# Final normalisation of a mixture-of-experts layer: roots in pairs, shifts on VectorE, late gathers between the roots

### Which function is being tuned?

```python
def _layernorm(x, axis=-1, eps=1e-05):
    m = jnp.mean(x, axis=axis, keepdims=True)
    v = jnp.var(x, axis=axis, keepdims=True)
    return (x - m) / jnp.sqrt(v + eps)
...
h = jax.nn.relu(jnp.einsum('ecd,ehd->ech', de, fc1_w) + fc1_b)
eo = jnp.einsum('ech,ehd->ecd', h, fc2_w) + fc2_b
gathered = eo.reshape(E * cap, Dm)[flat_idx]
out = jnp.sum(gathered * (gates * w)[:, :, None], axis=1)
...
x = _layernorm(x + out, axis=-1)
```

### Which lines change?

`root` handles two groups at once and leaves the shift out; VectorE computes the shift of the two groups in one operation (`shift`), one block after the statistics of the second. The normalisations stand one block later, the last two groups' together. The four gathers of the second late unit stand ahead of the four roots; before, they stood behind the second, fourth, sixth and seventh of eight.

```diff
-        minus_half = sb("minus_half", [P, 4])
+        minus_half = sb("minus_half", [P, 2, 4])
...
-    APPLY_SLOT = 7
+    APPLY_SLOT = 8
...
             def normalise(g):
 
-                act.wait_ge(s["fshift_done"], g + 1)
+                act.wait_ge(s["fshift_done"], g // 2 + 1)
...
-                        if 0 <= slot - APPLY_SLOT < GROUPS:
+                        if 0 <= slot - APPLY_SLOT < GROUPS - 1:
                             normalise(slot - APPLY_SLOT)
+                        if slot - APPLY_SLOT == GROUPS - 2:
+                            normalise(GROUPS - 1)
...
+            def shift(k):
+
+                g = slice(2 * k, 2 * k + 2)
+                dve.wait_ge(s["frstd_done"], k + 1)
+                dve.scalar_tensor_tensor(fshift[:, g, :], fmean[:, g, :, 0], -1.0, frstd[:, g, :], ALU.mult, ALU.mult)\
+                   .then_inc(s["fshift_done"], 1)
+
             def normalise_last(g):
 
-                dve.wait_ge(s["fshift_done"], g + 1)
+                dve.wait_ge(s["fshift_done"], g // 2 + 1)
...
-                        if 0 <= slot - STAT_SLOT - 1 < GROUPS:
-                            normalise_last(slot - STAT_SLOT - 1)
+                        at = slot - STAT_SLOT - 2
+                        if at in range(0, GROUPS, 2):
+                            shift(at // 2)
+                        if 0 <= at < GROUPS - 1:
+                            normalise_last(at)
+                        if at == GROUPS - 2:
+                            normalise_last(GROUPS - 1)
...
-            def root(g):
-
-                hold(pool, s["fmean_done"], GROUP * (g + 1), v["pool_held"])
+            def root(k):
+
+                g = slice(2 * k, 2 * k + 2)
+                hold(pool, s["fmean_done"], 2 * GROUP * (k + 1), v["pool_held"])
                 pool.tensor_scalar(fvar[:, g, :], fmean[:, g, :, 1], EPS, None, ALU.add).then_inc(s["fstep"], 1)
-                pool.tensor_scalar(fshift[:, g, :], fmean[:, g, :, 0], -1.0, None, ALU.mult).then_inc(s["fstep"], 1)
-                pool.wait_ge(s["fstep"], 2 * g + 1)
-                pool.tensor_tensor(frstd[:, g, :], fvar[:, g, :], minus_half[:, :], ALU.pow).then_inc(s["frstd_done"], 1)
-                pool.wait_ge(s["fstep"], 2 * g + 2)
-                pool.wait_ge(s["frstd_done"], g + 1)
-                pool.tensor_tensor(fshift[:, g, :], fshift[:, g, :], frstd[:, g, :], ALU.mult)\
-                    .then_inc(s["fshift_done"], 1)
+                pool.wait_ge(s["fstep"], k + 1)
+                pool.tensor_tensor(frstd[:, g, :], fvar[:, g, :], minus_half[:, :, :], ALU.pow).then_inc(s["frstd_done"], 1)
...
-            for g in range(GROUPS):
-                root(g)
-                if g in (1, 3, 5, 6):
-                    gather_late(1, ((1, 3, 5, 6).index(g),))
+            for k in range(GROUPS // 2):
+                gather_late(1, (k,))
+                root(k)
```

More of the change, by code:

```diff
@@ L1591, in late_root @@
                 pool.wait_ge(s["lstep"], 2 * n + 1)
-                pool.tensor_tensor(lrstd[:, n, :], lvar[:, n, :], minus_half[:, 0:UM], ALU.pow).then_inc(s["lrstd_done"], 1)
+                pool.tensor_tensor(lrstd[:, n, :], lvar[:, n, :], minus_half[:, 0, :], ALU.pow).then_inc(s["lrstd_done"], 1)
                 pool.wait_ge(s["lstep"], 2 * n + 2)
@@ L1605, in save_late @@
                         .then_inc(s["late_saved"], 16)
-            pool.memset(minus_half[:, :], -0.5).then_inc(s["half_set"], 1)
+            pool.memset(minus_half[:, :, :], -0.5).then_inc(s["half_set"], 1)
             pool.wait_ge(s["half_set"], 1)
```

### What does the profiler show before the change?

One profiled execution on the slowest core, in us unless ns is written; L12 is line 12 of the kernel. 1 busy time (PEld: TensorE's weight loads), 2 busy tenths in 40 slices (PEclk: granted clock), 3 DMA queues, 4 the chain that ended last, 5 costly groups with the idle time before them and its releaser, 6 DMA issues.

```text
span 794.1 us, 16845 instructions
## 1 busy us (share of the span) xinstructions
PE 734.0 (92%) x5407; PEld 655.6 (83%) x5407; DVE 536.0 (67%) x1390; ACT 348.5 (44%) x723; POOL 487.8 (61%) x558
## 2 busy tenths in 40 slices
PE   4999999999999999985799999999999999999950
PEld 2788888888888888775699999999999999999940
DVE  7567787787878787887485656657556565653761
ACT  4444434444444344541153544535444452545752
POOL 4457878787878787575365534445544345553865
PEclk9999999999999999997699999999999999999985
DMA  7314431222222221421405352343524134332941
GB/s 239 109 48 96 104 90 54 66 66 67 66 62 65 57 61 47 128 82 46 160 27 159 47 139 44 94 103 54 159 36 144 39 72 133 55 47 35 316 161 51
DMA packets 56307, 72.10 MB, mean 91 GB/s; under 512 B 7870, under 2 KB 47550, under 8 KB 54336
## 3 DMA queue, kind: packets, MB, share of 16 engines
q1 hardware_dynamic: 41792, 53.60, 21.5%
q0 software_dynamic: 14464, 17.87, 12.7%
HBM read 49.24 MB, written 22.22 MB: 90 GB/s over the span
## 4 chain that ended last, share of the span: by engine, by line
PE 80%; POOL 5%; DVE 5%; issue 3%; DMA 3%; ACT 2%; SPq 1%; POOLq 0%; DVEq 0%; ACTq 0%
PE ps_h L1342 7%; PE ps_h L1343 7%; PE ps_h L1344 7%; PE ps_out L1342 7%; PE ps_out L1344 7%; PE ps_out L1343 7%; PE ps_o L565 6%; PE ps_mix L543 3%; PE ps_mix L541 3%; PE ps_mix L542 3%; PE ps_mix L681 3%; PE ps_t L598 2%; PE ps_o L571 2%; PE ps_y L541 2%; PE ps_y L543 2%
## 5 line engine op out<-in xcount | busy, mean ns | idle before, releaser
L1564 POOL DMA_INDIRECT acc_rows<-rows_out,acc_at_u x56 | 92.0, 1643 | 141.6 <-ACT rows_out L1309 128.8
L1342 PE MATMUL ps_out<-w_hi,h_hi 128*128 128x256 f32 x512 | 144.4, 282 | 3.3 <-DVE h_lo L1429 3.3
L1285 ACT ACTIVATE hidden<-ps_h,b_all 128x512 f32<-128x512 f32 x128 | 87.6, 686 | 135.5 <-PE ps_h L1344 110.2
L1344 PE MATMUL ps_out<-w_hi,h_lo 128*128 128x256 f32 x512 | 144.6, 282 | 0.0
L1343 PE MATMUL ps_out<-w_lo,h_hi 128*128 128x256 f32 x512 | 144.6, 282 | 0.0
L1427 DVE CAST h_hi<-hidden 128x512 fp32r<-128x512 f32 x112 | 50.4, 450 | 113.6 <-ACT hidden L1285 113.1
L1342 PEld LDWEIGHTS ps_out<-w_hi,h_hi 128*128 128x128 f32 x512 | 97.2, 190 | 9.5 <-DVE h_lo L1429 4.0
L1342 PE MATMUL ps_h<-xg_hi,w_hi 128*128 128x512 f32 x256 | 103.3, 404 | 1.4 <-DVE xg_lo L1419 1.4
L1429 DVE TENSOR_TENSOR h_lo<-hidden,h_hi 128x512 fp32r<-128x512 f32 x128 | 89.3, 697 | 19.0 <-ACT hidden L1285 15.2
L1343 PE MATMUL ps_h<-xg_lo,w_hi 128*128 128x512 f32 x256 | 101.5, 396 | 0.0
L1343 PEld LDWEIGHTS ps_out<-w_lo,h_hi 128*128 128x128 f32 x512 | 97.1, 190 | 5.1
(11 more groups left out here) (213 smaller groups left out, 1723.9 us busy)
## 6 DMA issues: line engine op xcount, KB each, us to landing
landing<-in_w1T SPq DMA_DIRECT2D x7, 1024.0 KB, 4.8
landing<-in_w SPq DMA_DIRECT2D x7, 1024.0 KB, 7.3
xt_raw<-in_xT SPq DMA_DIRECT2D x32, 128.0 KB, 4.6
x_tok<-in_xk SPq DMA_DIRECT2D x32, 128.0 KB, 2.1
x_again<-in_xT SPq DMA_DIRECT2D x32, 128.0 KB, 2.8
acc_rows<-x SPq DMA_DIRECT2D x32, 128.0 KB
x_rows<-x SPq DMA_DIRECT2D x32, 128.0 KB
acc_all<-acc_rows SPq DMA_DIRECT2D x8, 512.0 KB, 8.9
```

The lines of the kernel that those rows point to most:

```text
L1285: act.activation(hidden[:, k % 2, :], ps_h[k % 2][:, :], ACT.Relu, bias=bias).then_inc(s["relu_done"], 1)
L1342: pe.matmul(out_, a_hi, b_hi, start=first, stop=False, skip_group_check=True)
L1344: return pe.matmul(out_, a_lo, b_hi, start=False, stop=last, skip_group_check=True)
L1564: pool.indirect_dma_start(acc_rows, bass.IndirectOffsetOnAxis(ap=acc_at_u[:, par, m:m + 1], axis=0), rows_out[:, par, m, :], None, compute ...
```

### What were the times without the change?

| | |
|---|---|
| median of 3 runs | 799.17 us (798.41 to 799.41) |
| profiled execution | 796.03 us, span of its records 794.1 us |
| busy: PE / DVE / ACT / POOL | 734.0 / 536.0 / 348.5 / 487.8 us |
| chain that ended last | PE 80%, POOL 5%, DVE 5%, issue 3%, DMA 3%, ACT 2% |

### What happened to the run time?

Faster: a run takes 0.8% less time than it did.

The changed kernel took 791.88 us (median, 791.67 to 792.50) against 799.29 us (798.41 to 800.33) for the kernel before: a ratio of 0.992, 95% interval 0.9902 to 0.9938, so 5.0 to 7.8 us faster. The forecast was 793.8 us; the median lies 0.4 us under its range. The profiled execution of the changed kernel took 792.50 us, its records span 790.7 us, 3.4 us less than the trace before.

The account below looks back on a forecast made before the run. The prediction took a VectorE, GpSimd, VectorE chain to bound the tail; the late rows' sum, beginning near 764.8 instead of 770.21 us, gave 799.17 - 5.4, about 793.8 us, range 792.3 to 796.2.

Parts of the forecast that it names:

- The limit: In the last 60 us: a chain VectorE, GpSimd, VectorE delays GpSimd's scatters of the late rows; TensorE no longer limits.
- VectorE's room: In the tail: VectorE, with one shift more every second block, just keeps TensorE's pace of 2.82 us a block.
- The sum: Tail estimate: the sum of the late rows begins near 764.8 us instead of 770.21, 5.4 us earlier.
- The 128x8 root: GpSimd's root at doubled width: about 1.70 us against 1.05 for 128x4, taken from the attention's rows.
- The last statistics: In the tail: the eighth group's statistics end near 761.2 us, at 2.82 us a block.
- the pair's root with its semaphores: On GpSimd: about 2.4 us for the root of two groups; the last one brings the tail to 763.6 us.
- The shift and two normalisations: After the last root: 1.2 us, so the sum of the late rows begins near 764.8 us.
- GpSimd's work for a pair and a gather: In the tail: root 2.4 us and gather 2.13 us, about 4.8 us, below two blocks (5.64 us).
- What follows the late rows' sum: The end of the kernel: does not change, and the late gathers, issued earlier, should have landed.
- the last gather no longer stands between the last statistics and the last root: On GpSimd in the tail: the new gather order clears the way to the last root; no separate size given.
- The way to the other side: VectorE waits for each wide root, stalling splits and TensorE some 1.6 us in four pairs; slower by over 0.2%: 0.06.
- The sum for this case: Whole kernel: the four stalls of some 1.6 us eat the 5.4 us gain; it ends near 800.8 us.

### Why the prediction came out as it did

**The main cause.** In the tail, GpSimd had more work than fits into the pace at which TensorE delivers blocks. Two groups and a late gather kept it for 7.13 us, while two blocks take 5.64 us; VectorE, which needs its shifts, waited for it 8.9 us in all, and the sum of the late rows began late. The change brings GpSimd's work below the pace: the period is 5.65 us, with 1.25 us of waiting in it. From the first late gather to the late rows' sum it takes 30.35 instead of 35.49 us, 5.1 us less. Moving the shift to VectorE is enough by itself: with that alone, single roots and the old order, the kernel took 791.57 us against 799.50 us, ratio 0.992, the same as with the whole change. The parts do not add up: with the whole change GpSimd has 4.40 us of work in a period, with the shift moved alone 5.06 us, and the period is 5.65 us in both. Other limits stand there. TensorE needs 5.64 us; with the shift alone moved, VectorE is busy 5.93 of 6 us; with the whole change, the round from statistics to root, shift, normalisation, split and next statistics takes 5.66 us (757.13 - 751.47 by the last part of the statistics). That TensorE is busy without a gap tells nothing here: from 742 to 760 us it was so in the kernel before too, since it begins its blocks ahead of the splits.

**What held.** The limit was named rightly, a chain between VectorE and GpSimd with TensorE no longer setting the end; so was VectorE's room, which was said to be just enough for TensorE's pace (a round of 5.66 us against 5.64 us). The sum gave 30.1 us from the first late gather to the late rows' sum (764.8 - 734.72) and 5.4 us saved; the traces show 30.35 and 5.1 us. The 128x8 root took 1.67 to 1.68 us against the 1.70 us taken from the attention's rows. That the sum came within 0.3 us is in part luck, for its terms were off both ways. The last statistics end 26.7 us after the first late gather, forecast 26.5 us. From there to the shift, forecast 2.4 us for the pair's root with its semaphores, it took 2.8 us (763.20 to 765.98), of which the two operations of the root are 2.55 us. The shift and two normalisations, forecast 1.2 us, took 0.86 us. GpSimd's work for a pair and a gather, forecast 4.8 us, was 4.40 us. What follows the late rows' sum stayed at 23.9 us in both traces, as assumed.

**What was mis-sized or mis-assigned.** The prediction counted it as part of the gain that the last gather no longer stands between the last statistics and the last root. That part is not there: with the gathers reordered and nothing else changed the kernel took 797.16 us against 798.07 us, ratio 0.9988 (0.9977 to 1.0000), for GpSimd's work, and not its order, filled the time; with the gathers put back in the changed kernel the gain stayed (ratio 0.9927). It did not part the wider root from the move of the shift. The pair without the move of the shift reached 794.89 us, ratio 0.9955: GpSimd's work in a period fell to 5.7 us, still just above the pace, and the period was 6.01 us, since GpSimd (0.31 us) and VectorE (0.81 us) each waited for the other once. And the time saved, forecast at 5.4 us, came out at 7.4 us in the medians; the tail that was summed up gives 5.2 us of it.

**The way to the other side.** VectorE's wait for each wide root was feared at 1.6 us a pair; it was 0.25 to 0.27 us, and 1.89 us ahead of the last one, where no block is left to hold up. TensorE shows no wait for VectorE in the trace after, and 0.2 us in the second trace of the same kernel. The sum for this case was also off: four stalls of 1.6 us less the 5.4 us give 799.17 + 6.4 - 5.4 = 800.2 us, not 800.8 us.

**What stays open.** The median fell by 7.4 us (interval 5.0 to 7.8), the tail in the two traces by 5.2 us: 59.4 to 54.2 us from the first late gather to the end. A second pair of traces gives 5.2 us too (60.0 to 54.8 us). The 5.2 us lie inside the interval; the other 2 us are not placed. Both profiled executions of the kernel before (796.03 and 796.54 us) lie at or under the low end of its other runs (796.6 to 800.3 us), so what its slower executions do was not seen; both of the changed kernel (792.50 and 793.65 us) were the slowest of the four runs timed with them. In the eight traces of this study the first late gather starts anywhere from 734.1 to 737.7 us, on code that does the same work up to there. The four kernels' traces with the wider constant of -0.5 begin it at 736.5 to 737.7 us, three of the other four at 734.1 to 734.7 us and one at 736.5 us; whether the shifted addresses matter was not tried.

**Reading GpSimd's rows.** When the shift alone was moved, its rows promised 1.2 us less in two groups, and the period lost 2.07 us of work. The Trainium skill, "Perfetto Trace Analysis", section "GPSIMD Engine Instruction", advises to time this engine's instructions by the spacing of their starts and not by the reported durations; these traces agree: from gather to gather it is 7.13 us before, and 5.65 us less a wait of 0.59 us, so 5.06 us, with the shift moved.

### What carries over to other kernels?

When a helper engine serves a pipeline, compare its work for one round, from start to start of the same instruction and less its waits, with the pace of the engine that should lead. If it is above, take work off it until it is below; here reordering it changed nothing, and what was taken off beyond that point brought nothing. Being near the pace is not enough where the two engines wait for each other: with 5.70 us of work the period was 6.01 us, set by the round through both. Look also at the engine that takes the work over: VectorE had room for the shift, but none beyond it. Tiny operations are the first to move: the shift of one group, an operation of 128x4 that VectorE does in 0.13 us, cost GpSimd about 1 us (2.07 us for two groups), more than its rows say.

### What did the runs show of the hardware?

- Four operations of 128x4 taken off GpSimd gave back 2.07 us in a period of 7.13 us, 0.52 us each, where their rows add up to 1.20 us. Two of 128x8 put back into the kernel with paired roots cost 1.30 us (4.40 to 5.70 us of work), where their rows show 0.44 us.
- The row of one late gather on GpSimd shows 1.65 to 1.68 us behind a root, and 2.12 to 2.21 us in most places behind the short product of the shift. These rows do not show how long the engine is kept: the operation behind a gather starts before the gather's row ends (752.88 us against 751.77 + 1.66 = 753.43 us).
- A root (`pow`) on GpSimd took 1.03 to 1.05 us for 128x4 and 1.67 to 1.69 us for 128x8. Exceptions are 1.33 us for three of the eight 128x4 ones with the shift alone moved, and 2.18 us for three of the four 128x8 ones with the gathers put back. Apart from these, doubling the width is not doubling the time.
- The 128x512 multiplications at the start of the program took 0.63 us and from some point on 0.39 us, while the granted clock read 1.00 (2.4 GHz) throughout. At 389 us the same shape took 0.63 us under a reading of 0.50 (1.2 GHz), so at the start the reading of 1.00 is not borne out by the rows. In the eight traces that point came at different times: from 16.45 us on before, later than 19.42 us in the first trace after.
